# Score products of two attention stages contract over 16 or 17 rows instead of 32

**Profile.** One profiled execution on the slowest core, in us unless ns is written; L12 is line 12 of the kernel. 1 busy time (PEld: TensorE's weight loads), 2 busy tenths in 40 slices (PEclk: granted clock), 3 DMA queues, 4 the chain that ended last, 5 costly groups with the idle time before them and its releaser, 6 DMA issues. The chain is left out here.

```text
span 5843.9 us, 119454 instructions
## 1 busy us (share of the span) xinstructions
PE 4889.5 (84%) x34045; PEld 3371.9 (58%) x34045; DVE 3202.2 (55%) x9147; ACT 2325.0 (40%) x5857; POOL 1895.5 (32%) x2148
## 2 busy tenths in 40 slices
PE   4519994767669999799996678869999999979999
PEld 4406763555556666566665645546666666646665
DVE  1146762444444666444443446657777777735454
ACT  3314550000002333334432211127777777745555
POOL 0003331111442444222216710015444545433333
PEclk9999995555786999899995555559999999989999
DMA  0011111111220111133321111110000000023332
GB/s 9 7 37 24 28 25 24 40 40 40 49 55 12 28 26 25 42 77 79 83 62 38 42 30 26 26 26 9 11 9 10 11 11 8 9 46 76 71 75 60
DMA packets 522889, 205.69 MB, mean 35 GB/s; under 512 B 491164, under 2 KB 513805, under 8 KB 522637
## 3 DMA queue, kind: packets, MB, share of 16 engines
q1 hardware_dynamic: 522764, 204.15, 15.8%
HBM read 158.15 MB, written 45.91 MB: 35 GB/s over the span
## 5 line engine op out<-in xcount | busy, mean ns | idle before, releaser
L3083 POOL TENSOR_TENSOR att_P<-att_P,att_rden 125x498 f32<-125x498 f32 x512 | 520.2, 1016 | 633.5 <-DVE att_rden L3354 633.5
L3270 ACT ACTIVATE att_P<-att_pS,att_nb 125x249 f32<-125x249 f32 x1024 | 471.3, 475 | 0.3 <-DVE att_nb L3362 0.3
L2474 DVE TENSOR_TENSOR moe_hT<-moe_silu,moe_pH 128x498 f32<-128x498 f32 x384 | 258.7, 674 | 325.4 <-ACT moe_silu L2460 325.4
L3691 ACT ACTIVATE sw_hT<-sw_pH,sw_b 128x498 f32<-128x498 f32 x512 | 317.8, 672 | 243.0 <-PE sw_pH L3645 243.0
L3186 PEld LDWEIGHTS att_pP<-att_ident,att_P 124*125 124x125 f32 (+1 forms) x2048 | 262.1, 187 | 180.9 <-issue 180.9
L3186 PE MATMUL att_pP<-att_ident,att_P 124*125 124x124 f32 (+1 forms) x2048 | 352.1, 294 | 3.8 <-POOL att_P L3083 2.4
L3362 DVE TENSOR_REDUCE att_nb<-att_pS 125x2 f32<-125x498 f32 x512 | 322.7, 667 | 58.6 <-PE att_pS L3174 56.9
L3277 ACT ACTIVATE att_PTr<-att_pP 125x498 f32<-125x498 f32 x512 | 304.4, 594 | 98.0 <-PE att_pP L3186 92.0
L2460 ACT ACTIVATE moe_silu<-moe_pH 128x498 f32<-128x498 f32 x384 | 225.1, 586 | 285.5 <-PE moe_pH L2417 199.5
L586 POOL TENSOR_TENSOR att_norm_centered<-att_F,att_norm_sum 125x256 f32<-125x256 f32 (+1 forms) x128 | 85.1, 665 | 639.0 <-DVE att_norm_sum L581 638.7
L3645 PE MATMUL sw_pH<-sw_xT,sw_w 64*128 64x249 f32 x2048 | 286.0, 398 | 0.0
(11 more groups left out here) (452 smaller groups left out, 12064.6 us busy)
## 6 DMA issues: line engine op xcount, KB each, us to landing
moe_share<-mixing SPq DMA_DIRECT2D x64, 498.0 KB
sw_share<-mixing SPq DMA_DIRECT2D x64, 498.0 KB
att_F<-h_stream SPq DMA_DIRECT2D x192, 62.5 KB
att_X<-h_stream SPq DMA_DIRECT2D x192, 62.5 KB
ffn_w<-in_w1b SPq DMA_DIRECT2D x128, 32.5 KB
ffn_w<-in_L_ffn_W SPq DMA_DIRECT2D x128, 32.0 KB
h_stream<-att_H SPq DMA_DIRECT2D x64, 62.5 KB
ffn_F<-h_stream SPq DMA_DIRECT2D x64, 62.5 KB
```

The costliest lines, as they stand in the source:

```text
L2474: v.tensor_tensor(hT[:, u, k, :, :], sl[:, k % 3, :, :], pH[:, k % 3, :, T:2 * T], ALU.mult).then_inc(*hid_ready.one())
L3083: g.tensor_tensor(own, own, bc(rden[:, j % 2, c, :], T), ALU.mult).then_inc(*scaled.one())
L3270: ins = a.activation(P[:, r, c, t, :], pS[:, 2 * r + c, t * T:(t + 1) * T], ACT.Exp, bias=nb[:, r, c, t:t + 1], accum_out=den[:, r, c, t:t ...
L3691: a.activation(hT[:, k % 4, :, :], pH[:, place, :, 0:T], ACT.Relu, bias=b1[:, k:k + 1]).then_inc(*hid_ready.one())
```

**Timings so far.**

- time, median of 3: 5845.8 us (5826.31 to 5849.45)
- profiled execution, its own time: 5845.8 us
- its span: 5843.9 us
- TensorE busy: 4889.5 us (84%)
- VectorE busy: 3202.2 us (55%)
- ScalarE busy: 2325.0 us (40%)
- mean granted TensorE clock: 0.842
- stage 0, first to last score product: 421.7 to 881.8 us
- stage 1, first to last score product: 1757.1 to 2443.5 us

**Task.**

```python
# stage 0 (L0_attn): N = 249 tokens, 4 heads of 16 channels, 64 sequences
def _L0_attn_ref(x, Wq, bq, Wk, bk, Wv, bv, Wo, bo):
    ...  # q, k, v per head; softmax(q k^T * 16 ** -0.5) v; output projection

# stage 1 (in L1_ffn): the same, causal, with rotary positions and 2 key heads repeated
    k = jnp.repeat(k, NREP, axis=1)
    scores = jnp.einsum('bhtd,bhsd->bhts', q, k) / jnp.sqrt(jnp.float32(HD))
    causal = jnp.tril(jnp.ones((Tx, Tx), dtype=bool))
    scores = jnp.where(causal[None, None], scores, jnp.float32(-1e+30))
    att = jax.nn.softmax(scores, axis=-1)
    y = jnp.einsum('bhts,bhsd->bhtd', att, v).transpose(0, 2, 1, 3).reshape(Bx, Tx, Cx)
```

**Change tried.** In both stages `by_query` contracts over D = 16 rows of a head and `by_key` over DV = 17, where both contracted over all 32. The partitions at which the operands start, the widths, the data in memory, the waits and the order stay. The rows left out are zeros, or, for `by_query`, also row 16, which is zero in q.

```diff
@@ stage_attention0, by_query
-                        ins = pe.matmul(pS[:, 2 + s % 2, t * T:t * T + T], qT[r:r + 32, u, b, t * OFF:t * OFF + PT],
-                                        kT[r:r + 32, u, b, :], start=True, stop=True, tile_position=(r, 0))
+                        ins = pe.matmul(pS[:, 2 + s % 2, t * T:t * T + T], qT[r:r + D, u, b, t * OFF:t * OFF + PT],
+                                        kT[r:r + D, u, b, :], start=True, stop=True, tile_position=(r, 0))
@@ stage_attention0, by_key
-                        ins = pe.matmul(pS[:, s % 2, t * T:t * T + T], kT[r:r + 32, u, b, t * OFF:t * OFF + PT],
-                                        qmT[r:r + 32, b, :], start=True, stop=True, tile_position=(r, 0))
+                        ins = pe.matmul(pS[:, s % 2, t * T:t * T + T], kT[r:r + DV, u, b, t * OFF:t * OFF + PT],
+                                        qmT[r:r + DV, b, :], start=True, stop=True, tile_position=(r, 0))
@@ stage_attention1, by_query
-                    return pe.matmul(pS[:, 2 + s % 2, out], qT[r:r + 32, u % 2, b, q], kT[r:r + 32, u, b, k],
+                    return pe.matmul(pS[:, 2 + s % 2, out], qT[r:r + D, u % 2, b, q], kT[r:r + D, u, b, k],
                                      start=False, stop=True, tile_position=(r, 0), skip_group_check=True)
@@ stage_attention1, by_key
-                    return pe.matmul(pS[:, s % 2, out], kT[r:r + 32, u, b, k], qmT[r:r + 32, b, q],
+                    return pe.matmul(pS[:, s % 2, out], kT[r:r + DV, u, b, k], qmT[r:r + DV, b, q],
                                      start=False, stop=True, tile_position=(r, 0), skip_group_check=True)
```

**Outcome.** The edit cost 2.8% of the run time.

The changed kernel takes 6029.1 us (median of 4 runs, 5962.5 to 6040.8) against 5845.1 us before (4 runs, 5826.3 to 5849.5): a ratio of 1.0277, 95% interval 1.0234 to 1.0320. It is slower by 184 us in these medians. All 23 runs of the changed kernel lie between 5962.5 and 6045.4 us with a median of 6001.2, 156 us above before, and the ratio agrees with those (1.0277 x 5845.1 = 6007 us), so 156 to 184 us is as exact as the price is known. The profiled execution took 5997.2 us and has a span of 5995.3 us. The instructions of every engine and their order are the same.

The account below looks back on a forecast made before the run. The prediction took TensorE to bound both attention stages and summed 5845.8 us before plus 0 us for the narrowed products and weight loads. It predicted 5848 us, range 5825 to 6110.

Parts of the forecast that it names:

- likeliest case: Whole kernel: 0 us for some 4096 narrowed products and their weight loads, time within 0.5% of before; chance 0.54.
- TensorE bounds both stages: Both attention stages: TensorE busy all 100 us at full clock in stage 0, 92 of 100 at 0.91 in stage 1.
- The rows of the contraction do not carry the time of a product: Score products: at about 249 columns, 410 ns with 32 rows, 398 with 64, 386 with 124; so 0 us each.
- Query and key products still run side by side: Score products in different row groups: start partitions 0, 32, 64 and 96 stay, so the pairing was expected to stay.
- The clock may count the rows in use: Mainly stage 1: fewer rows could keep TensorE's clock low, 256 us more, near 6100 us; slower overall given 0.40.
- Which stage loses: Stage 1 could stay at 0.50, 826 us instead of 570; stage 0's clock of 1.00 for hundreds of us suggested a margin.
- The upper end of the range: Whole kernel: 6110 us; a stage 1 staying at the low clock would give a time near 6100 us.

**Why the prediction was right in its range and wrong in its likeliest case.**

**The main cause.** With 16 and 17 rows in place of 32, the score products keep TensorE as busy as before, yet the chip grants it a lower clock. In stage 0 the clock from 520 to 820 us went from 1.00 to 0.74 and the products in that time from 2809 to 2146 (0.76 of before). The stage grew from 460.1 to 595.0 us, by 135 of the 151 us by which the traced execution grew. The rows that were taken away held zeros or met zeros: they did no work for the result, and they held the clock up. With 30 rows the stage took 459.6 us, with 24 rows 477.5, with 16 rows in the query products alone 471.5, with 16 and 17 rows 595.0.

**TensorE bounds both stages: right.** It was busy 100 of 100 us in stage 0 before and after and 92 of 100 us in stage 1, and a lower clock went into the time: 707 products in 100 us at 0.71 against 948 at 1.00 in stage 0, and in stage 1 692 at 0.78 against 768 at 0.91.

**The rows of the contraction do not carry the time of a product: right at an equal clock.** The shortest query and key products of stage 0 take 368 ns with 16 or 17 rows, as with 32 (367). The Trainium skill, "TensorE: Matmul & The Clock Gate", section "Why this matters for your kernels", says that a product with 32 rows takes the time of one with 128, and the trace agrees: in stage 0 before, a product of 249 columns took 410 ns with 32 rows and 391 with 124. But the forecast put 0 us for all 4096 narrowed products and their weight loads into its sum, as the whole of the likeliest case. That is the step that failed: through the clock the mean of a query product rose from 410 to 482 ns and that of its weight load from 190 to 225, while the shortest load stayed at 178. The forecast took its means from several stages, clocks and row counts (its 386 ns for 124 rows is a mean over products with 124 and with 125 rows of a later stage); such means do not separate the rows from the clock.

**Query and key products still run side by side: right.** They start 0.01 to 0.02 us apart in stage 0 after, as before.

**The clock may count the rows in use: named as the way to the other side, and what happened, but given 0.40 for slower.** The argument for it, that busy time alone does not raise the clock, since TensorE was busy 19.35 of 20 us at 0.50 early in stage 1, held. After the change it shows in the other direction too: TensorE was busy without a gap from 484 us, and the clock fell from 1.00 to 0.50 at about 491 us. The same page of the Trainium skill gives in its section "HAM oscillation — how this bites in real kernels" the rule that long idle gaps of TensorE throttle its clock. Here it fell without one; the measurement decides.

**Which stage loses: wrong.** The forecast held stage 0 to be safe, since its clock had stood at 1.00 for hundreds of us, and priced stage 1 at 256 us, as if it stayed at the low clock throughout. The 1.00 before did not show how near it was to falling. With 16 and 17 rows in stage 0 alone the kernel took 137 us more than before, with them in stage 1 alone 62 us more. Stage 1 did reach the high clock in the end (763 products in 100 us at 0.92, against 768 at 0.91 before), only later: 144 to 146 us after its first score product in the two traces with 16 and 17 rows there, against 100 to 102 in three of the four traces with 32 rows and 52 to 54 in the fourth. In the trace with narrow products in stage 1 alone the clock stayed lower after the rise too (692 products at 0.78 from 2100 to 2200 us).

**The time fell inside the range in good part by luck.** The upper end of the range came from a stage 1 that would never speed up, about 6100 us. The measured 6029.1 us came mostly from a stage 0 whose clock alternated between the two levels from 463 us on, and in a smaller part from stage 1.

**What the runs rule out, and what stays open.** A row group that is only partly filled is not the cause: 30 of 32 rows cost nothing (5835.5 against 5830.7 us, ratio 0.9990 to 1.0025). The query products are not the cause alone: with 16 rows in them and 32 in the key products stage 0 grew by 11 us, with 16 and 17 rows in both by 130 to 135. Narrow key products alone were not run, so how the loss splits between the two kinds is open. With 66 rows in place of 124 and 125 in the products of probabilities and values of stage 0, the clock stayed at 1.00 and the stage at 461.5 us, so rows cannot be summed over a stage whatever product they are in. Where and how the chip counts them is open, and so is whether rows with other values than zero would hold the clock better or worse. So is the exact price of stage 1: the prices of stage 0 alone (137) and stage 1 alone (62) make 199 us against 156 to 184 for both together, and the moment at which its clock rises differs from trace to trace.

**What to carry to other kernels.**

Rows of zeros in a contraction cost TensorE no time of their own, and in a stage that is bound by it they can hold the clock: before narrowing a product to its real rows, read the granted clock of the stage, and after it compare that clock and the products per 100 us, not the busy share, which stayed at 100%. Price such a change for both clock levels in every stage that it touches; a clock of 1.00 in the trace before says nothing of the margin for half the rows. No narrowing gained time here: 30 of 32 rows cost nothing, 24 cost 0.8%, 16 and 17 cost 2.8%.

**What the runs showed of the hardware that was not expected.**

- The granted clock of TensorE went from 1.00 to 0.50 (1.2 GHz) while it was busy without a gap, in products with 16 and 17 rows; with 30 and 32 rows in the same instructions it stayed at 1.00 from 520 to 820 us.
- The loss is steep, not proportional: 0 us of stage 0 with 30 rows, 17 with 24, 135 with 16 and 17.
- Rows of zeros held the clock up: taking them away lowered it, though they add nothing to the result.
- TensorE was busy for 20 us without a gap, from 1780 to 1800 us before, and its clock stayed at 0.50.
- The changed kernel scatters more: 5962.5 to 6045.4 us in 23 runs, against 5826.3 to 5849.5 in 4 of the one before (and 5820.7 to 5849.4 in the 16 beside most of the experiments). An alternating clock in stage 0 is not enough for that: with narrow products in stage 0 alone 4 runs lay within 24.5 us.
